# Layer-0 attention of an AdaLN transformer: the split and one eviction moved from ScalarE to VectorE, the query doubling to GpSimd, and the gates' affine step made before the transpose

**Profile.** One profiled execution on the slowest core, in us unless ns is written; L12 is line 12 of the kernel. 1 busy time (PEld: TensorE's weight loads), 2 busy tenths in 40 slices (PEclk: granted clock), 3 DMA queues, 4 the chain that ended last, 5 costly groups with the idle time before them and its releaser, 6 DMA issues.

```text
span 1270.0 us, 36667 instructions
## 1 busy us (share of the span) xinstructions
PE 1180.3 (93%) x13525; PEld 796.4 (63%) x13525; DVE 994.7 (78%) x2872; ACT 931.6 (73%) x1401; POOL 592.1 (47%) x790
## 2 busy tenths in 40 slices
PE   3899999999997899996899999999689999999998
PEld 2555555555544667775455555555468888888876
DVE  5799999999967787756788889888457777777763
ACT  1699999999994565542898988888467676767775
POOL 2344444444422343314556555565256666666653
PEclk7799999999999999998899999999889999999999
DMA  5411111111002122101100000000000000000000
GB/s 146 148 39 39 38 40 38 38 37 40 25 10 59 48 56 60 46 20 41 70 14 15 19 15 16 18 15 19 7 1 9 18 10 18 9 17 9 18 9 28
DMA packets 48061, 41.93 MB, mean 33 GB/s; under 512 B 5376, under 2 KB 46688, under 8 KB 47360
## 3 DMA queue, kind: packets, MB, share of 16 engines
q1 hardware_dynamic: 47872, 39.45, 11.0%
HBM read 35.09 MB, written 4.34 MB: 31 GB/s over the span
## 4 chain that ended last, share of the span: by engine, by line
PE 43%; ACT 4%; issue 4%; DVE 1%; POOL 0%; ACTq 0%; DVEq 0%; POOLq 0%
PE psum_all L2818 25%; PE psum_all L2364 9%; PE psum_all L2350 4%; PE psum_all L2104 2%; ACT a_probs_late L2429 2%; ACT a_probs L2429 1%; PE psum_all L2316 1%; PE psum_all L2865 1%; PE psum_all L2375 0%; PE psum_all L2096 0%; DVE ffn_gated L2974 0%; PE psum_all L2680 0%; PE psum_all L2326 0%; PE psum_all L2336 0%; ACT sel_loaded L2429 0%
## 5 line engine op out<-in xcount | busy, mean ns | idle before, releaser
L2818 PE MATMUL psum_all<-ffn_hi,weights_r 128*128 128x512 f32 x704 | 282.5, 401 | 10.7 <-issue 5.1
L2818 PE MATMUL psum_all<-ffn_lo,weights_r 128*128 128x512 f32 x704 | 277.5, 394 | 0.0
L700 ACT ACTIVATE probs<-psum_all 128x1024 f32<-128x1024 f32 x256 | 252.2, 1030 | 4.8 <-PE psum_all L595 3.3
L2782 POOL TENSOR_TENSOR ffn_lo<-ffn_full,ffn_hi 128x512 fp32r<-128x512 f32 x143 | 185.1, 1302 | 130.1 <-ACT ffn_hi L2895 97.4
L2818 PEld LDWEIGHTS psum_all<-ffn_hi,weights_r 128*128 128x128 f32 x704 | 133.6, 190 | 47.2 <-issue 9.5
L2818 PEld LDWEIGHTS psum_all<-ffn_lo,weights_r 128*128 128x128 f32 x704 | 133.9, 190 | 26.3
L608 PE MATMUL psum_all<-probs,vpad 128*32 128x257 f32 x2048 | 138.8, 388 | 0.2 <-ACT probs L700 0.2
L2907 ACT ACTIVATE ffn_full<-psum_all,scales 128x512 f32<-128x512 f32 x128 | 88.2, 689 | 68.8 <-PE psum_all L2818 68.7
L2429 ACT ACTIVATE a_probs<-psum_all 128x1024 f32<-128x1024 f32 x128 | 123.4, 1025 | 10.0 <-PE psum_all L2350 7.1
L2782 DVE TENSOR_TENSOR ffn_lo<-ffn_full,ffn_hi 128x512 fp32r<-128x512 f32 x64 | 54.4, 851 | 79.9 <-ACT ffn_hi L2910 79.9
L405 POOL TENSOR_TENSOR a_vareps<-a_moments,eps 128x2 f32<-128x2 f32 x64 | 17.9, 280 | 166.5 <-DVE a_moments L442 166.5
(11 more groups left out here) (234 smaller groups left out, 2742.2 us busy)
## 6 DMA issues: line engine op xcount, KB each, us to landing
a_mod_gate<-modulation_table SPq DMA_DIRECT2D x64, 128.0 KB, 2.9
X<-in_x SPq DMA_DIRECT2D x32, 128.0 KB, 3.0
a_mod_norm<-modulation_table SPq DMA_DIRECT2D x32, 128.0 KB, 3.0
f<-in_f SPq DMA_DIRECT2D x2, 2048.0 KB, 10.1
e_mod_norm<-modulation_table SPq DMA_DIRECT2D x32, 128.0 KB, 3.2
out<-X SPq DMA_DIRECT2D x16, 256.0 KB, 2.3
e_gates<-modulation_table SPq DMA_DIRECT2D x32, 64.0 KB, 2.7
weights<-in_h SPq DMA_DIRECT2D x2, 1024.0 KB, 7.7
```

Of the source, the lines that this page charges most:

```text
L700: nc.scalar.activation(probs[:, c % 4, :, :, 0:T].rearrange("p r k q -> p (r k) q"), SC[c % 2].rearrange("p (a q) -> p a q", q=T), ACT.Tan ...
L2782: subtract(lo[layer][:, k, :], full[layer][:, k, :], hi[layer][:, k, :].bitcast(F32), ALU.subtract).then_inc(done[layer], 1)
L2818: ins = nc.tensor.matmul(dst, weights[:, w0:w0 + P], part[layer][:, k, :], start=first and i == 0, stop=last and i == len(parts) - 1)
```

**Old kernel.**

- time, median of 3 runs: 1273.59 us (1271.87 to 1276.53)
- the profiled execution: 1271.87 us, span 1270.0 us
- TensorE busy: 1180.3 us, 93%
- VectorE busy: 994.7 us, 78%
- ScalarE busy: 931.6 us, 73%
- GpSimd busy: 592.1 us, 47%
- granted TensorE clock, mean: 0.976 of full speed

**Task.**

```python
x_norm = _layernorm(x, gamma, beta)
q = (x_norm @ w_q).reshape(B, T, HEADS, HEAD_DIM).transpose(0, 2, 1, 3)
k = (x_norm @ w_k).reshape(B, T, HEADS, HEAD_DIM).transpose(0, 2, 1, 3)
v = (x @ w_v).reshape(B, T, HEADS, HEAD_DIM).transpose(0, 2, 1, 3)
q = _l2_normalize(q)
k = _l2_normalize(k)
align = jnp.einsum('bhqd,bhkd->bhqk', q, k)
resonance = 0.5 + 0.5 * jnp.tanh((align - COLLAPSE_THRESHOLD) * SHARPNESS)
gate_q = 0.25 + 0.75 * jax.nn.sigmoid(jnp.einsum('bhtd,d->bht', q, g_q))
gate_k = 0.25 + 0.75 * jax.nn.sigmoid(jnp.einsum('bhtd,d->bht', k, g_k))
modulation = resonance * gate_q[..., :, None] * gate_k[..., None, :]
fused = jnp.einsum('bhqk,bhkd->bhqd', modulation, v)
...
return fused @ w_o + b_o
```

**Modification.**

- The eviction of hT and the cast that makes the high part (split_high) go from ScalarE to VectorE. In a step, VectorE now makes high part, low part and key doubling of batch b+2 one after the other at its end, instead of the low part and the doublings of b+1 at the start of the next step.
- The query doubling goes from VectorE to GpSimd, as a multiplication by a tile of ones.
- ScalarE makes one tanh on both kinds of gates (64 columns) in place of two; the query gates' scale and bias are applied while they are spread to 256 columns, before the transpose, and the eviction of gT becomes a plain copy. Biases come from a tile in SBUF.
- VectorE's order in a step changes: residual before heads_out, norm_1b after values and logits_out.

```diff
@@ -310,8 +310,8 @@
     X, ident, ident16 = sbuf["X"], sbuf["ident"], sbuf["ident16"]
     vpad, probs = sbuf["vpad"], sbuf["probs"]
     wqk, wv, wo, gammacol, betacol, gqk = (sbuf[k] for k in ("wqk0", "wv0", "wo0", "gamma", "beta", "gqk"))
-    minus_half, eps = sbuf["minus_half"], sbuf["eps"]
-    tanh_bias, gate_k_bias, gate_q_bias = -COLLAPSE * SHARPNESS, 0.625, 0.3125
+    minus_half, eps, biases = sbuf["minus_half"], sbuf["eps"], sbuf["biases"]
+    tanh_bias, gate_k_bias, gate_q_bias = (biases[:, i:i + 1] for i in range(3))
 
     mod_norm = [sb(f"mod_norm{i}", [P, 2, D]) for i in range(2)]
     mod_gate = [sb(f"mod_gate{i}", [P, 2, D]) for i in range(2)]
@@ -326,14 +326,13 @@
     squares, qkn = sb("squares", [P, 64, HD]), sb("qkn", [P, 2, TT, D])
     norm2, norm2c, seed, rnorm = (sb(n, [P, 64]) for n in ("norm2", "norm2c", "seed", "rnorm"))
     nw = [sb(f"newton{i}", [P, 64]) for i in range(6)]
-    logits, gate_in, gate_k = sb("logits", [P, 64]), sb("gate_in", [P, 64]), sb("gate_k", [P, TT * H])
-    tanh_k = sb("tanh_k", [P, TT * H])
-    tanh_q = [sb(f"tanh_q{i}", [P, TT, D]) for i in range(2)]
+    logits, gate_in, gate_tanh = sb("logits", [P, 64]), sb("gate_in", [P, 64]), sb("gate_tanh", [P, 2, TT, H])
+    gate_k, gate_q = sb("gate_k", [P, TT * H]), [sb(f"gate_q{i}", [P, TT, D]) for i in range(2)]
     stack = [sb(f"stack{i}", [P, 2, TT * H, 4, HD], F16) for i in range(2)]
     qT = [sb(f"qT{i}", [P, G, T], F16) for i in range(2)]
     kT = [sb(f"kT{i}", [P, G, T], F16) for i in range(2)]
     gT, oT = sb("gT", [P, T]), sb("oT", [P, T])
-    unread = sb("unread", [P, 1])
+    unread, ones16 = sb("unread", [P, 1]), sb("ones16", [P, 2], F16)
 
     SC = [psum[:, 1024 * i:1024 * (i + 1)] for i in range(2)]
     PO = psum[:, 2048:2048 + UNIT]
...
@@ -578,7 +577,7 @@
                     wait(pe, gT_done, n)
                     wait(pe, x_done, n - 1)
                     for t in range(TT):
-                        last = nc.tensor.transpose(PG[:, t * P:(t + 1) * P], tanh_q[p][:, t, :], ident[:, :])
+                        last = nc.tensor.transpose(PG[:, t * P:(t + 1) * P], gate_q[p][:, t, :], ident[:, :])
                     last.then_inc(gates_psum, 1)
 
                 def scores(b, p, c):
@@ -662,36 +661,25 @@
                     nc.scalar.activation(squares[:, :, :].rearrange("p a d -> p (a d)"), PQ, ACT.Square).then_inc(squares_done, 1)
 
                 def gate(n, p):
-                    by_kind = gate_in[:, :].rearrange("p (t k v) -> p t k v", t=TT, k=2)
                     act.wait_ge(gate_in_done, n + 1)
-                    nc.scalar.activation(tanh_k[:, :].rearrange("p (t v) -> p t v", t=TT), by_kind[:, :, 1, :],
-                                         ACT.Tanh, scale=0.5 / SPLIT_SCALE).then_inc(tanh_k_done, 1)
+                    wait(act, gates_done, n)
+                    nc.scalar.activation(gate_tanh[:, :, :, :].rearrange("p k t v -> p t k v"),
+                                         gate_in[:, :].rearrange("p (t k v) -> p t k v", t=TT, k=2),
+                                         ACT.Tanh, scale=0.5 / SPLIT_SCALE).then_inc(gate_tanh_done, 1)
+
                     wait(act, gates_psum, n - 1)
-                    nc.scalar.activation(tanh_q[p][:, :, :].rearrange("p t (v d) -> p t v d", d=HD),
-                                         by_kind[:, :, 0, :].unsqueeze(3).broadcast_to([P, TT, H, HD]), ACT.Tanh, scale=0.5 / SPLIT_SCALE)
-                    act.wait_ge(tanh_k_done, n + 1)
                     wait(act, values_done, n)
-                    nc.scalar.activation(gate_k[:, :], tanh_k[:, :], ACT.Identity, bias=gate_k_bias, scale=0.375).then_inc(gates_done, 1)
+                    act.wait_ge(gate_tanh_done, n + 1)
+                    nc.scalar.activation(gate_k[:, :], gate_tanh[:, 1, :, :].rearrange("p t v -> p (t v)"), ACT.Identity,
+                                         bias=gate_k_bias, scale=0.375)
+                    nc.scalar.activation(gate_q[p][:, :, :].rearrange("p t (v d) -> p (t v) d", d=HD),
+                                         gate_tanh[:, 0, :, :].rearrange("p t v -> p (t v)").unsqueeze(2).broadcast_to([P, TT * H, HD]),
+                                         ACT.Identity, bias=gate_q_bias, scale=0.1875).then_inc(gates_done, 1)
 
                 def gT_out(n):
                     act.wait_ge(gates_psum, n + 1)
                     wait(act, oT_done, n)
-                    nc.scalar.activation(gT[:, :], PG, ACT.Identity, bias=gate_q_bias, scale=0.1875).then_inc(gT_done, 1)
-
-                def turned_out(n, p):
-
-                    act.wait_ge(turned, n + 1)
-                    wait(act, vl_psum, n)
-                    nc.scalar.copy(hT[p][:, :], PT[:, 0:T]).then_inc(hT_done, 1)
-
-                def split_high(n, p):
-
-                    act.wait_ge(qkn_done, n + 1)
-
-                    wait(act, kstack_psum, n - 1)
-                    wait(act, qstack_psum, n - 1)
-
-                    nc.scalar.copy(part(p, 0), normed()).then_inc(hi_done, 1)
+                    nc.scalar.copy(gT[:, :], PG).then_inc(gT_done, 1)
 
                 def prob(b, c):
                     act.wait_ge(scores_ready, b * CHUNKS + (c + 1))
@@ -711,10 +699,6 @@
                             square(b + 2)
                         if c == 5 and there(b):
                             gT_out(b)
-                        if c == CHUNKS - 1 and there(b + 3):
-                            turned_out(b + 3, 1 - p)
-                        if c == CHUNKS - 1 and there(b + 2):
-                            split_high(b + 2, p)
 
                 every(act, step)
 
@@ -729,11 +713,19 @@
                     nc.gpsimd.tensor_tensor(tiles(n), tiles(n), mod_gate[p][:, 1:2, :].broadcast_to([P, TT, D]),
                                             ALU.add).then_inc(x_biased, 1)
 
+                def pair_up(dst, src):
+
+                    return nc.gpsimd.tensor_tensor(dst, src, ones16[:, 0:1].unsqueeze(2).unsqueeze(3).broadcast_to([P, TT * H, 2, HD]), ALU.mult)
+
+                def double_queries(n, p):
+
+                    pool.wait_ge(lo_done, n + 1)
+                    pair_up(stack[p][:, 0, :, 3:1:-1, :], stack[p][:, 0, :, 0:2, :]).then_inc(query_stacked, 1)
+
                 def step(b, p):
-                    fresh = there(b + 3) and b != -3
+                    fresh = there(b + 3) and not (isinstance(b, int) and b == -3)
                     if fresh:
                         norm_1(pool, b + 3)
-                    if fresh:
                         modulate(pool, b + 3, 1 - p)
                     if there(b):
                         gate_out(b, p)
@@ -741,14 +733,20 @@
                         norm_2(pool, b + 3)
                     if isinstance(b, int) and b in (B - 2, B - 1):
                         following["root"](pool, b - (B - 2))
+                    if there(b + 2):
+                        double_queries(b + 2, p)
+
+                nc.gpsimd.memset(ones16[:, :], 1.0).then_inc(ones_set, 1)
+                pool.wait_ge(ones_set, 1)
                 every(pool, step)
 
             @block.vector
             def _(dve):
                 def turned_out(n, p):
-                    dve.wait_ge(hT_done, n + 1)
+                    dve.wait_ge(turned, n + 1)
 
                     wait(dve, vl_psum, n)
+                    nc.vector.tensor_copy(hT[p][:, :], PT[:, 0:T]).then_inc(hT_done, 1)
                     nc.vector.tensor_scalar(xnT[:, :], PT[:, T:2 * T], gammacol[:, :], betacol[:, :], ALU.mult, ALU.add).then_inc(xnT_done, 1)
 
                 def square_sums(n):
@@ -795,6 +793,15 @@
                                             rnorm[:, :].rearrange("p (t k h) -> p t k h", t=TT, k=2).unsqueeze(4).broadcast_to([P, TT, 2, H, HD]),
                                             ALU.mult).then_inc(qkn_done, 1)
 
+                def split_high(n, p):
+
+                    dve.wait_ge(qkn_done, n + 1)
+
+                    wait(dve, kstack_psum, n - 1)
+                    wait(dve, qstack_psum, n - 1)
+
+                    nc.vector.tensor_copy(part(p, 0), normed()).then_inc(hi_done, 1)
+
                 def split_low(n, p):
                     dve.wait_ge(hi_done, n + 1)
                     nc.vector.tensor_tensor(part(p, 1), normed(), part(p, 0), ALU.subtract).then_inc(lo_done, 1)
@@ -803,11 +810,6 @@
 
                     dve.wait_ge(lo_done, n + 1)
                     nc.vector.tensor_copy(stack[p][:, 1, :, 2:4, :], stack[p][:, 1, :, 0:2, :]).then_inc(key_stacked, 1)
-
-                def double_queries(n, p):
-
-                    dve.wait_ge(lo_done, n + 1)
-                    nc.vector.tensor_copy(stack[p][:, 0, :, 3:1:-1, :], stack[p][:, 0, :, 0:2, :]).then_inc(query_stacked, 1)
 
                 def logits_out(n):
                     dve.wait_ge(vl_psum, n + 1)
@@ -818,7 +820,7 @@
 
                     dve.wait_ge(newton, n * RSQRT_STEPS + RSQRT_STEPS)
                     dve.wait_ge(logits_done, n + 1)
```

(28 more changed lines are left out.)

**Forecast.** Nearly full engines, with work moved onto VectorE, were taken to bound layer 0's attention. The terms summed to +0.25 us a batch, taken as +0.17 with a shorter rstd wait; 32 batches cost 5.4 us, 1273.6 to 1279 us, range 1267 to 1291.

**After the run.** The edit cost 0.78% of the run time.

The changed kernel takes 1284.06 us (median of 5 runs, 1279.58 to 1286.62) against 1274.21 us before (5 runs): a ratio of 1.0078, 95% interval 1.0049 to 1.0106. It is slower by about 9.9 us. The ratios in this document are not the quotients of the medians given beside them; the two differ by up to 0.2%. The profiled executions have spans of 1270.0 and 1280.3 us.

The account below looks back on a forecast made before the run.

Parts of the forecast that it names:

- The slower outcome: Whole kernel: a time above the band of 0.5% around the old one, given a chance of 0.42.
- VectorE holds the batch: Layer 0's attention: VectorE, busy about 9.9 of some 10.7 us a batch, has no room for the added work.
- falls well below the batch's time: ScalarE in layer 0's attention: loses the 374 ns hT eviction, the 621 ns split and a wait, ceasing to matter.
- The eviction of hT: VectorE's step: gains the hT copy, 0.4 us, while its 0.40 us wait for ScalarE's hT goes.
- The cast: VectorE's step: gains the split's cast, 0.42 us by one cast of that shape, and gives up query doubling, 0.29 us.
- its chain: VectorE's step: split, subtract, double now stand without other work between, an estimated +0.15 us a batch.
- The wait for rstd: VectorE before the standardisation: the new order may remove this 0.22 us wait; the sum taken falls from +0.25 to +0.17 us.
- The doubling on GpSimd has room: GpSimd in layer 0's attention: busy only 20.5 of 50 us, so it can take the query doubling.
- behind this stage: The program after layer 0's attention: unchanged, so nothing added there.

**Why the prediction was right, and where its terms were off.**

The prediction said that three engines were nearly full, that the change moved work from ScalarE to VectorE, which had no more room, and that a batch (one of the 32 steps of layer 0's attention) would grow by 0.17 us, 5.4 us in all. Measured were 0.21 us a batch and 9.9 us in all (1284.1 after 1274.2 us, ratio 1.0078). The direction and the engine were right by their reasons. That the number a batch came out so near is in part luck: two terms were too low by 0.39 us together, and a gain that was not in the sum gave 0.27 us back. The slower outcome had a chance of 0.42, one within 0.5% of the old time 0.43.

**The main cause.** The high-part cast that VectorE took over, with the low part and the key doubling behind it at the end of the step, is what made the kernel slower: it lengthened VectorE's step by 0.41 us. The biases of ScalarE put back to constants left the period, the time of one batch, at 10.87 us (1282.7 us, ratio 1.0061, 1.0042 to 1.0081). With the cast then also back on ScalarE, and its two followers back at the start of VectorE's step, the period was 10.61 us for 10.64 in the kernel before, and the time that of the kernel before (1275.6 and 1273.7 us, ratio 1.0002, 0.9986 to 1.0019). The cast and the place of its two followers were moved together; how much is due to each was not measured.

**VectorE holds the batch: right.** The prediction had VectorE hold the batch and ScalarE cease to matter. Constant biases took 2.9 us in 50 off ScalarE, and the period did not move; ScalarE's wait for scores doubled to 1.07 us a batch instead. TensorE, which was busy 10.4 of the 10.64 us of a batch before, was busy 10.4 of 10.87 us then, so it didn't hold the batch either. That ScalarE "falls well below the batch's time" was wrong for the changed kernel itself: it stayed at 45.98 of 50 us busy, as before (45.87), and with constant biases it was at 43.08.

**The eviction of hT: right as an exchange.** The prediction set 0.4 us more work against 0.40 us of waiting saved. The copy took 424 ns. With the copy alone back on ScalarE (and constant biases) the wait came back at 0.40 us, and the period was 10.94 us against 10.87: nothing lost and 0.07 us gained by the move.

**The cast: right in length, its chain too low by 0.13 us.** The 0.42 us was read from one instruction of the same shape; it measured 417 ns. With 0.29 us for the query doubling given up and 0.15 us for the chain that now stands without other work between, the prediction had the split at +0.28 us a batch, before some 0.08 us for overlap. It measured +0.41 us. The cast came to 0.45 us from start to start, the subtraction, which now waits for the cast, grew from 0.60 to 0.73, and of the two doublings' 0.38 us only 0.17 went, as they had overlapped their neighbours.

**The wait for rstd: the step that failed.** Before the standardisation of the layer norm, VectorE waits for the reciprocal deviation (rstd) that GpSimd makes from VectorE's moments. The prediction let the new order shorten this wait of 0.22 us, which took its sum from +0.25 to +0.17 us. The wait grew to 0.39 us, and with the instructions around it this part of the step grew by 0.18 us: 0.26 us from the -0.08 that was assumed. In both kernels the standardisation starts 1.2 to 1.3 us behind the moments that rstd is made from; the new order left 0.83 us of VectorE's work in between, where the two doublings, heads_out and the residual had been 1.10 us. "The doubling on GpSimd has room" was right: it ended with the moments (within 0.02 us) and did not hold rstd up in the changed kernel. With the cast back on ScalarE and constant biases it ended 0.40 us behind them.

**A gain that was not in the sum.** Four small instructions of VectorE's rsqrt (the Newton steps) lost less to GpSimd instructions beside them: 0.27 us a batch from start to start, 1.52 to 1.32 us by their mean durations. That GpSimd is the cause is read from the ends that coincide, and from the kernel with the standardisation placed beside the doubling (below); it was not isolated for these four.

**The biases in a tile: overlooked.** Every chunk instruction of ScalarE went from 1030 to 1114 ns. In the kernel before, that edit alone gave 1278.5 us (ratio 1.0029, 1.0013 to 1.0046) with a period of 10.73 for 10.64 us. In the changed kernel it hides behind VectorE except in the last two batches, which together took 0.9 us longer with it.

**The total.** The steady part, 29 intervals, grew by 6.8 us, near the forecast. Another 1.3 us came at the start, 0.8 us in the last two batches, and about 1 us behind this stage, which the prediction had at zero; the start was not isolated, and the last part is within the 3 us by which it scatters between the kernels measured.

**What to carry to other kernels.**

Work taken from one nearly full engine and given to another has to be paid there, unless it replaces a wait of that length. Of two moves of about 0.42 us here, the hT copy replaced a 0.40 us wait and was free; the cast lengthened VectorE's step by 0.41 us, and with it moved back the batch was 0.26 us shorter. Price a move from start to start: a dependent chain loses the overlap with its neighbours (0.13 us here), and an instruction given up saves less than its duration (0.17 for 0.29 us). When an order changes, count the work that is left between an instruction that another engine waits for and the one that waits for its answer. When an instruction's operand changes from a constant to a tile, price it on every instruction that uses it.

**What was unexpected of the hardware.**

- An instruction of VectorE can be lengthened to the end of a GpSimd instruction beside it: 128x64 instructions took 566 and 550 ns before and 228 and 312 ns after, while another went from 203 to 508 ns. With VectorE's moments ahead of the residual and GpSimd's query doubling behind its rstd work, the 1.04 us doubling began 0.14 us ahead of two 128x128 standardisations; the first of these took 0.98 us, to 0.08 us behind the end of the doubling, and the second 0.33 (344 ns each otherwise), and the kernel went to 1298 us. The Trainium skill (SBUF — State Buffer, Who interferes with whom) says that VectorE and GpSimd share one pair of ports, held exclusively for a whole instruction, and names tensor_scalar in its two-port modes and instructions with two SBUF inputs as those that contend. This trace fits it: a tensor_scalar and a tensor_tensor with two SBUF inputs are among the lengthened ones. In which mode the tensor_scalar ran, no run here shows.
- 91 ns more on each chunk instruction of a nearly full ScalarE (1121 for 1030 ns, eight a batch) made the batch only 0.09 us longer, since the engine's 0.52 us wait for TensorE took up most of it.
